# Self-attention with 128-wide heads: the next group's input transposes and their low halves move together in the last but one head

**Profiler page.** The page is one execution under the profiler, slowest core; times in us unless marked ns, Lnnn a source line. Parts: engine busy times, 40 slices in busy tenths (PEclk is TensorE's granted clock), DMA queues, the critical chain, the costliest instruction groups (busy, mean ns, idle before and its releaser), DMA issues. The chain is left out here.

```text
span 3414.3 us, 54436 instructions
## 1 busy us (share of the span) xinstructions
PE 3027.6 (89%) x17844; PEld 2191.3 (64%) x17844; DVE 2118.5 (62%) x4069; ACT 1737.3 (51%) x4719; POOL 1558.6 (46%) x1101
## 2 busy tenths in 40 slices
PE   8997999999999992786798898998997889869999
PEld 6775555556555551333677787787876777757777
DVE  5444777777777764887667667767675666542221
ACT  4444666667666664544445444444443777631111
POOL 2222555555555550111477677677787444400000
PEclk9998999999999996898999999999998999979999
DMA  2111000000000003111422322322322211131100
GB/s 87 47 52 41 7 25 12 25 12 25 12 25 12 12 13 130 40 48 48 143 83 83 131 72 99 115 87 84 112 87 77 88 51 52 35 141 37 37 25 13
DMA packets 76091, 198.33 MB, mean 58 GB/s; under 512 B 5792, under 2 KB 7328, under 8 KB 72736
## 3 DMA queue, kind: packets, MB, share of 16 engines
q1 hardware_dynamic: 75936, 196.27, 16.9%
HBM read 162.56 MB, written 33.69 MB: 57 GB/s over the span
## 5 line engine op out<-in xcount | busy, mean ns | idle before, releaser
L1689 POOL TENSOR_TENSOR sb_terms<-sb_terms 128x1040 f32<-128x1040 f32 (+2 forms) x160 | 616.7, 3854 | 260.7 <-DVE sb_terms L1772 253.1
L815 POOL TENSOR_TENSOR ma_probs<-ma_probs,ma_rsum 128x512 f32<-128x512 f32 x512 | 523.0, 1040 | 402.3 <-DVE ma_rsum L835 400.3
L829 DVE TENSOR_REDUCE ma_negmax<-ma_scores 128x1 f32<-128x512 f32 x512 | 342.9, 675 | 135.9 <-PE ma_scores L1024 135.3
L925 ACT ACTIVATE ma_probs<-ma_scores,ma_negmax 128x512 f32<-128x512 f32 x512 | 359.7, 703 | 46.9 <-DVE ma_negmax L829 46.8
L1772 DVE TENSOR_SCALAR sb_terms<-sb_idx,sb_table 128x520 f32<-128x520 int32 x512 | 357.0, 767 | 41.1 <-DMA sb_idx<-in_tm_indices 39.2
L1034 PE MATMUL ma_work<-ma_ident,ma_probs 128*128 128x128 f32 x2048 | 270.8, 275 | 23.7 <-POOL ma_probs L815 17.1
L1034 PEld LDWEIGHTS ma_work<-ma_ident,ma_probs 128*128 128x128 f32 x2048 | 233.7, 141 | 81.7 <-ACT ma_probsT L954 39.0
L1970 PE MATMUL sb_ring<-sb_xnT_high,sb_w_high 128*128 128x512 f32 x512 | 211.9, 414 | 27.0 <-DVE sb_w_low L1729 25.5
L1045 PE MATMUL ma_obank<-ma_probsT,ma_v 128*64 128x512 f32 x1024 | 233.8, 598 | 1.5 <-DVE ma_oT_low L854 1.5
L1970 PE MATMUL sb_ring<-sb_xnT_low,sb_w_high 128*128 128x512 f32 x512 | 206.7, 404 | 0.0
L1970 PE MATMUL sb_ring<-sb_xnT_high,sb_w_low 128*128 128x512 f32 x512 | 206.6, 403 | 0.0
(11 more groups left out here) (379 smaller groups left out, 7741.4 us busy)
## 6 DMA issues: line engine op xcount, KB each, us to landing
sb_w_raw<-in_sb_packs SPq DMA_DIRECT2D x66, 768.0 KB, 4.6
sb_wv_raw<-in_sb_w_quads SPq DMA_DIRECT2D x16, 1024.0 KB, 6.3
sb_idx<-in_tm_indices SPq DMA_DIRECT2D x32, 260.0 KB, 5.1
looked_up<-sb_found SPq DMA_DIRECT2D x32, 260.0 KB, 5.0
tm_row_low<-looked_up SPq DMA_DIRECT2D x5, 1040.0 KB, 12.2
sa_x<-in_x SPq DMA_DIRECT2D x4, 1024.0 KB, 9.3
sa_xres<-in_x SPq DMA_DIRECT2D x4, 1024.0 KB, 7.4
stream<-sa_y SPq DMA_DIRECT2D x4, 1024.0 KB, 5.1
```

What stands on the lines that cost most here:

```text
L815: pool.tensor_tensor(probs[:, r, :], probs[:, r, :], rsum[:, r:r + 1].broadcast_to([P, D]), ALU.mult).then_inc(probs_ready, 1)
L829: dve.tensor_reduce(negmax[:, u % KEPT:u % KEPT + 1], scores[u % RING][:, :], AX.X, ALU.max, negate=True).then_inc(negmax_ready, 1)
L925: act.activation(probs[:, r, :], scores[u % RING][:, :], ACT.Exp, bias=negmax[:, r:r + 1], accum_out=sums[:, r:r + 1]).then_inc(exps_ready, 1)
L1689: pool.tensor_tensor(out, left, right, ALU.add).then_inc(sums_made, 1)
```

**Old kernel.**

| what | value |
|---|---|
| time, median of three runs | 3417.7 us (3417.64 to 3417.72) |
| profiled execution | 3416.05 us, span 3414.3 us |
| busy share of the span | TensorE 89%, VectorE 62%, ScalarE 51%, GpSimd 46% |
| granted TensorE clock, 2350 to 2372 us | 1.00 |
| granted TensorE clock, 2372 to 2384 us | 0.65 |
| granted TensorE clock, 2384 to 2396 us | 0.92 |
| a projection of 12 matmuls at full clock (K, from 2386.68 us) | 2.79 us |

**Computes.**

```python
def _L1_attn_ref(x, Wqkv, bqkv, Wout, bout):
    H, Dh = (16, 128)
    b, s, _ = x.shape
    qkv = x @ Wqkv + bqkv
    qkv = qkv.reshape(b, s, 3, H, Dh).transpose(2, 0, 3, 1, 4)
    q, k, v = (qkv[0], qkv[1], qkv[2])
    scores = jnp.einsum('bhqd,bhkd->bhqk', q, k) / jnp.sqrt(Dh)
    causal = jnp.arange(s)[None, :] <= jnp.arange(s)[:, None]
    weights = jax.nn.softmax(jnp.where(causal[None, None, :, :], scores, NEG), axis=-1)
    out = jnp.einsum('bhqk,bhkd->bhqd', weights, v)
    return out.transpose(0, 2, 1, 3).reshape(b, s, H * Dh) @ Wout + bout

x = x + _L1_attn_ref(_layernorm(x, axis=-1), ...)   # then the cross-attention and the table MLP
```

**Change tried.** In head 14, TensorE makes all four transposes X0 to X3 ahead of the output product (before: two ahead and two behind it). VectorE makes all four low halves behind the lookup terms and ahead of the weight pack (before: two there, and two behind the pack and the half quad). Nothing else changes; ScalarE's order stays as it was.

```diff
@@ VectorE, per head @@
                         make_terms(g * (HEADS // 2) + h // 2, h % 2)
                         if h == HEADS - 2 and not last:
-                            low_xnT(g + 1, range(KD // 2))
+                            low_xnT(g + 1)
                         low_pack(n0 + (h + 2), h + 2)
                     if h % GB in (1, 2) and not (last and h // GB == QUADS - 1):
                         low_quad(g * QUADS + (h // GB + 1), h % GB - 1)
                     if crowded:
                         q_out(n0 + (h + 1), h + 1)
-                    if h == HEADS - 2 and not last:
-                        low_xnT(g + 1, range(KD // 2, KD))
@@ TensorE, per head @@
                     if before_inputs:
                         pe.wait_ge(xn_ready, g + 2)
-                        next_inputs(range(KD // 2))
+                        next_inputs(range(KD))
                     if h > 0:
                         if h == 1:
                             pe.wait_ge(y_copied, g * GB + GB)
                         output(n0 + (h - 1), h - 1, h + 1)
-                    if before_inputs:
-                        next_inputs(range(KD // 2, KD))
                     transpose_probs(h)
```

**Estimate beforehand.** Between two groups VectorE, not TensorE, was taken to bound the kernel for a short stretch. Three changes at 3.5 to 5.1 us give 10.5 to 15.3 us; with lag kept, 11.7 was taken: 3406.0 us, range 3401.0 to 3412.0.

**Effect.** New time over old: 0.9956, so close to no change.

The changed kernel takes 3402.6 us (median of 6 runs, 3401.34 to 3403.49) against 3417.71 us (median of 6, 3414.83 to 3420.40): ratio 0.9956, 95% interval 0.9944 to 0.9968. That is 15.1 us less by the medians; the two profiled spans differ by 12.5 us (3414.3 and 3401.8). The interval stands for 11 to 19 us.

The account below looks back on a forecast made before the run.

Parts of the forecast that it names:

- a wait of TensorE on the weight pack: Before the next head's projections at a change of group: TensorE waits some 4.4 us for the weight pack.
- the output product would wait for its low part: At the change of group: the output's low part still ends near 2384.4, where the product can start, against 2389.47 before.
- 3.5 to 5.1 us for each change of group: Gain per change of group: 5.1 us at full clock, 3.5 us if the granted clock is lowered; three give 10.5 to 15.3.
- the 11.7 us that was taken: Total gain over three changes of group, taken from 10.5 to 15.3 us because VectorE and GpSimd keep part of their lag.
- The term that was mis-sized: the pack: In VectorE's queue at the change of group: the second pair of low halves pushes the pack's end to about 2377.7.
- the row maximum: On VectorE at the change of group: its total work is unchanged, so the row maximum still begins near 2380.8.
- whether the shorter wait would lower the granted clock too: At the change of group: if so, the projections end near 2386.0 instead of 2383.3, and the gain is 3.5 us.
- VectorE's and GpSimd's lag: Over the three changes: both engines keep a part of their lag, so 11.7 us is taken from 10.5 to 15.3.
- strongest way to a slower kernel: Heads behind a change: VectorE and index loads pace them, gains are waited away, pack 1.3 us later thrice: 3421.6 us; slower 0.04.

**Why the prediction was right.**

**The main cause.** The kernel became faster because VectorE makes the third and fourth low half of the next group's inputs (it subtracts them from transposes that TensorE left in PSUM banks) ahead of a weight pack and half a quad of value weights, and so frees the PSUM bank that the attention product of the last but one head was waiting for. That wait was 7.71 us at each of the three changes of group, 23.1 us in all, and after the change there is none. With VectorE's reordering alone the kernel took 3400.99 us, the whole gain; with TensorE's reordering alone it took 3418.06 us, and the 23.1 us of waits stood.

**What the forecast had right.** It forecast 3406.0 us with a range from 3401 to 3412, and 3402.6 us was measured. It said that the 7.71 us would not be gained in full: a wait of TensorE on the weight pack would come in their place, and after it the output product would wait for its low part. Both are in the trace, with 3.11 us and 0.86 us.

**What was partly luck.** It forecast 3.5 to 5.1 us for each change of group. From the first transpose of the next inputs to the probabilities' transpose of head 15, the three changes became shorter by 5.8, 3.3 and 6.1 us: none lies within the forecast's bounds, two above and one below. Their sum, 15.2 us, is more than the 11.7 us that was taken, and the last group then gave back 4.9 us, where the forecast had taken off about 1.2. The two errors are of opposite sign, and so the total came out near the forecast.

**The term that was mis-sized: the pack.** The forecast let the two low halves that moved ahead push the pack's end back by their own 1.3 us, and so put the wait on the pack at 4.4 us. At the third change the pack ended just as early as before, counted from the start of the first low half: 2376.36 - 2370.00 = 6.36 us before, 2367.55 - 2361.18 = 6.37 us after. Its duration shrank from 5.16 to 3.98 us by what was put ahead of it. What sets its end is GpSimd. The timeline of GpSimd's first two additions, before and then after, shows it:

```profile
2370.16 4.58 POOL L1689 TENSOR_TENSOR sb_terms<-sb_terms 128x2080 f32<-128x2080 f32 x1 [2.38 <-DVE sb_terms L1772]
2374.82 3.77 POOL L1689 TENSOR_TENSOR sb_terms<-sb_terms 128x1040 f32<-128x1040 f32 x1
```

```profile
2361.34 4.60 POOL L1689 TENSOR_TENSOR sb_terms<-sb_terms 128x2080 f32<-128x2080 f32 x1 [2.37 <-DVE sb_terms L1772]
2366.02 3.83 POOL L1689 TENSOR_TENSOR sb_terms<-sb_terms 128x1040 f32<-128x1040 f32 x1
```

In both kernels GpSimd's first addition began 0.16 us behind the low halves, and the pack ended 1.62 us (before) and 1.61 us (after) behind the end of that addition: about the 1.75 us that a pack takes alone. So the pack had been standing behind the first addition. The low halves took 0.68 us each beside it, and 0.69 us at the start of the stage, where GpSimd was idle, so they filled time that VectorE would have spent standing. The two low halves that moved ahead were free there. That also brought the row maximum 1.1 us closer to the end of the lookup terms (9.66 us for 10.79), which the forecast had held fixed, and the output product with it: 6.2 us earlier, where 5.1 were forecast. The row maximum before:

```profile
2380.79 0.68 DVE L1747 TENSOR_REDUCE sb_negmax<-sb_ring 128x4 f32<-128x512 f32 x1
```

Two kernels with GpSimd's first two additions cut to 8 of 520 columns bear this out: behind the four low halves the pack then took 1.74 us, and in the old order TensorE's wait shrank from 7.71 to 1.51 us.

The Trainium skill says in "SBUF — State Buffer", section "Who interferes with whom", that a VectorE instruction with two SBUF inputs and a GpSimd instruction that reads SBUF contend for a pair of ports that is an exclusive lock, and that a VectorE instruction with at most one SBUF input, outside the modes that use two ports, does not contend. The trace agrees: the pack (two SBUF inputs) ends 1.6 us behind the first addition's end, and the low halves (one input in PSUM) keep their 0.68 us.

**The clock.** The forecast left open whether the shorter wait would lower the granted clock too. In the profile of the changed kernel it did so at one change of three: at the second some thirteen matmuls behind the wait ran at the lower of its two levels (0.63 us each for 0.40), the mean of the stretch was 0.85 and it took 23.3 us; at the first and third it stayed at 1.00 and they took 21.7 us. So the clock gave back part of the gain, but no longer at each change (before: 0.81, 0.87 and 0.82). In the profile of VectorE's reordering alone, where TensorE's wait is the same, the clock fell at two changes of three.

**What was given back.** The forecast took off about a tenth of the middle of its sum for VectorE's and GpSimd's lag. Between the changes the heads kept their times (223.6 us for 223.7 from the first change to the second, 222.9 for 223.4 from the second to the third), but the last group took 234.4 us where it had taken 229.5, from the probabilities' transpose of head 15 at the third change to the last one of the stage. The largest piece lies behind head 1. From the transpose of the probabilities in head 1 to that in head 2 it took 10.8 us before (2425.51 to 2436.34) and 14.7 us after (2410.75 to 2425.45), of which the next head returned 1.1. There the pack began beside an addition (ScalarE, VectorE, TensorE; after):

```profile
2407.90 1.49 ACT L1835 CAST sb_w_high<-sb_w_raw 128x1536 fp32r<-128x1536 f32 x1 [1.24 <-DMA sb_w_raw<-in_sb_packs]
2409.41 6.21 DVE L1729 TENSOR_TENSOR sb_w_low<-sb_w_raw,sb_w_high 128x1536 fp32r<-128x1536 f32 x1
2415.68 0.50 PE L1968 MATMUL sb_ring<-sb_xnT_high,sb_w_high 128*128 128x512 f32 x1 [2.34 <-DVE sb_w_low L1729]
```

Before it took 1.75 us there, as it began 0.16 us ahead of GpSimd's addition; after, its high half waited 1.24 us for the pack to land, and the pack began 0.02 us behind the addition's start. The two other groups have had this longer head all along (14.7 us in the kernel before). That the landing of the pack decides it was read from the timeline and not tried; the loss is not a fixed part of the change either, for with VectorE's reordering alone the pack began 0.02 us ahead of the addition, took 1.76 us, and the same head took 12.4 us. The forecast's strongest way to a slower kernel, that the heads behind a change wait the gain away, so came true for 4.9 of 15.2 us.

**What to carry to other kernels.**

When a matmul waits for a PSUM bank, look at what stands ahead of the bank's reader in the reading engine's queue; moving the producer on TensorE earlier gains nothing if the reader is held by its place. On VectorE, put instructions with an input in PSUM into the time in which GpSimd adds, ahead of those with two SBUF inputs: once the addition has begun, here the pack did not end before it did, so what went ahead of the pack was free. This holds only where the addition begins first; where the pack began first, it took 1.75 us and GpSimd waited. Whether the pack ahead of all four low halves would have been better still was not tried. And price what the moved work displaces: here 7.71 us of wait turned into 3.97 us of other waits.

**What the hardware showed that was not expected.**

A pack's subtraction of 128x1536 took 1.75, 3.98, 5.16 or 6.21 us according to where it began in GpSimd's addition, while its end stayed tied to the end of that addition: 1.61 or 1.62 us behind it in all three of the slow cases. With the first two additions cut it took 2.51 us and ended 1.62 us behind the third one. GpSimd pays when VectorE comes first: its addition of 128x2080 took 4.60 us where the pack stood behind it, 6.09 us where the pack had begun 0.16 us earlier, and 7.26 us where half a quad followed that pack. From the kernel before:

```profile
2390.91 6.09 POOL L1689 TENSOR_TENSOR sb_terms<-sb_terms 128x2080 f32<-128x2080 f32 x1 [10.10 <-DVE sb_terms L1772]
2424.15 7.26 POOL L1689 TENSOR_TENSOR sb_terms<-sb_terms 128x2080 f32<-128x2080 f32 x1 [9.25 <-DVE sb_terms L1772]
```

Two waits of TensorE of the same length in the changed kernel, 3.10 and 3.11 us, ended with the clock lowered in one case (the first matmuls behind it took 0.77 and 0.63 us) and not in the other (0.47 and 0.40 us):

```profile
2121.61 0.77 PE L1968 MATMUL sb_ring<-sb_xnT_high,sb_w_high 128*128 128x512 f32 x1 [3.10 <-DVE sb_w_low L1729]
2122.17 0.63 PE L1968 MATMUL sb_ring<-sb_xnT_low,sb_w_high 128*128 128x512 f32 x1
...
2367.79 0.47 PE L1968 MATMUL sb_ring<-sb_xnT_high,sb_w_high 128*128 128x512 f32 x1 [3.11 <-DVE sb_w_low L1729]
2368.09 0.40 PE L1968 MATMUL sb_ring<-sb_xnT_low,sb_w_high 128*128 128x512 f32 x1
```

With VectorE's reordering alone a wait of 3.10 us was followed by 0.47 us at the first change and by 0.77 us at the third. What the clock does after a wait of this length can't be read from the wait alone.
